# Expert blocks in order of arrival, the last batch's tail placed between blocks, and 24 of 32 output tiles summed inside the block loop

## The chip, the cores and the metric

The kernel runs on one core of one Trainium2 chip. The metric is the device time of one execution in microseconds (us). Times of the kernel before: 820.97 us, the median of 3 runs (819.49 to 823.91).

## The reference, cut to what matters

For 8 batches of 512 tokens with 256 features: a modulated layernorm, a causal attention, a second modulated layernorm, and a mixture of 32 experts of which each token takes 6, with a shared expert beside them.

```python
h = layernorm(x) * (1 + ca) + sa
x = x + ga * attn(h)                       # per batch, causal, 512 keys
h = layernorm(x) * (1 + cb) + sb
topk_idx, tw = route(h)                    # 6 of 32 experts per token
routed = sum over e of combine[:, e] * ((silu(h @ g_e.T) * (h @ u_e.T)) @ dn_e.T)
shared = (silu(h @ sg.T) * (h @ su.T)) @ sd.T
x = x + gb * (routed + shared)
```

## The kernel before

**Batches.** `run_batches` (L289) works through the 8 batches. While batch b is in attention, the routing, the shared expert and the placing of batch b - 1 run beside it ("late" work). Placing (`place`, L1106) gives each of a token's 6 choices a row in the expert's own area of `sorted_dram`; GpSimd writes the rows there with indirect DMAs (`scatter`, L500: 24 DMAs a batch, one per tile of 128 tokens and choice).

**Tail of the last batch.** The last batch has no next batch to hide behind. Its group choice, both halves of the shared expert (`share`, L623, L895, L1130, in PSUM banks 2 and 3), expert choice, ranks (`rank_of`, L644, `read_ranks`, L1095), placing, shared output (`share_out`, L635, then `gate_share`, `add_share`) follow in L755 to L763 on TensorE, L949 and L950 on ScalarE and L1296 to L1307 on VectorE. TensorE starts on the blocks only when `share_gated` says that the last shared output is through (L762).

**Tables and blocks.** The rows of each expert are cut into blocks of 128; 224 blocks in all. VectorE computes two tables of (expert, first row): the first (L1277 to L1285) holds full blocks that are sure before the last batch is placed (the first 136), the second (L1310 to L1321) the rest, computed before the first block's VectorE work. `run_blocks` (L323) then runs the same software pipeline on each engine, in turns of 8 blocks: the first turn unrolled, then two loops. For a block: SyncE loads its 128 rows (`load_rows`, L434, 8 buffers, so up to 8 blocks ahead); TensorE transposes them (`turn_rows`, L773); ScalarE copies (`copy_rows`, L951); TensorE multiplies with the expert's gate and up weights (`up`, L781), one block later; ScalarE applies silu (L958); VectorE reads where the results go (`read_dest`, L1330) and multiplies (`hidden`, L1341); TensorE transposes that two blocks later (`turn_hidden`, L791); ScalarE copies it (L964); TensorE multiplies with the down weights three blocks later (`down`, L802); VectorE copies the result out of PSUM (`copy_out`, L1350); GpSimd writes the 128 rows to `y_dram` with an indirect DMA (`scatter_outputs`, L528). A result buffer is used again 8 blocks later, once its DMA has landed. GpSimd writes the last batch's first 12 scatters before the blocks (L526) and the other 12 three at a time behind the results of blocks 0 to 3 (L538 to L541). SyncE also writes one block of zero rows behind each expert's last row, two per turn (L427 to L432).

**Output tiles.** After all blocks, `run_tiles` (L359) works through 32 tiles of 128 tokens in groups of 8: SyncE loads the 6 rows of each token (`load_outputs`, L367, 768 KB a tile, 8 buffers), TensorE sums four of them through the identity (`sum_rows`, L814) and VectorE does the rest in four steps (`pair`, `add_sum`, `gate`, `add_x`, L1360 to L1378); ScalarE issues the store (`store`, L973).

## Time and profile before

| | us |
|---|---|
| median of 3 runs | 820.97 |
| the profiled execution's own time | 821.71 |
| its span, first to last instruction | 819.9 |
| TensorE busy in the span | 732.5 (89%) |
| VectorE busy | 468.3 (57%) |
| GpSimd busy | 410.3 (50%) |
| ScalarE busy | 314.4 (38%) |

The mean granted TensorE clock was 0.966 of full speed and the DMAs moved 146.64 MB. "Busy" leaves out waits, semaphores, register work and DMA issues. Read the shares by stretch and not over the whole: the batches take up to about 316 us of the span, the last batch's tail up to 348, the blocks up to 740, and the output tiles the rest, and each of these has another limit.

### The profile page before, as it was taken

Reading aid. Unit: us, or ns where it says so; the run is one execution under the profiler, and the core shown is the slowest. Engines: PE = TensorE matmul, PEld = TensorE weight load, DVE = VectorE, ACT = ScalarE, POOL = GpSimd, SP = SyncE. Lnnn points to the kernel's source line nnn. Section 1 sums busy time; section 2 is a strip of 40 time slices with the busy share of each in tenths; the row PEclk is TensorE's granted clock in tenths of the full one; section 3 lists DMA queues with packets and bytes.
Section 4 is the critical chain, followed back from the end, with each engine's and each line's share of the span. In section 5 each row is a group of like instructions: output and inputs, shape, how many; then the busy total and the mean of one; then the engine's idle time right before and its main releaser. Section 6 shows DMA issues by size and latency. Waiting matters only on the chain.

```text
span 819.9 us, 19703 instructions
## 1 busy us (share of the span) xinstructions
PE 732.5 (89%) x3614; PEld 562.9 (69%) x3615; DVE 468.3 (57%) x1677; ACT 314.4 (38%) x955; POOL 410.3 (50%) x440
## 2 busy tenths in 40 slices
PE   3979989999989995677999999999999999985996
PEld 2665756566565764355888888888888888864764
DVE  3348586868586587652545545555454545543665
ACT  2343434343444432032444444444444444430000
POOL 1000747575756657467655656555665656560000
PEclk9999999999999996888999999999999999996999
DMA  4696323232322227455565756566565555417997
GB/s 156 206 358 200 123 77 122 85 122 84 122 75 108 100 84 277 135 175 190 181 206 182 218 180 215 184 207 188 181 188 155 158 153 148 139 38 302 409 417 305
DMA packets 85182, 146.64 MB, mean 179 GB/s; under 512 B 13827, under 2 KB 67485, under 8 KB 84896
## 3 DMA queue, kind: packets, MB, share of 16 engines
q1 hardware_dynamic: 60576, 87.02, 33.3%
q0 software_dynamic: 19968, 55.09, 18.3%
q10 hardware_dynamic: 4608, 4.20, 1.5%
q8 instruction: 11, 0.18, 0.1%
q14 instruction: 19, 0.16, 0.1%
HBM read 81.85 MB, written 68.59 MB: 183 GB/s over the span
## 4 chain that ended last, share of the span: by engine, by line
PE 68%; DVE 9%; DMA 6%; ACT 5%; issue 4%; POOL 1%; DVEq 0%; SPq 0%; ACTq 0%; POOLq 0%
PE bank L786 23%; PE bank L807 12%; PE bank L777 6%; PE bank L631 5%; DMA gu_s<-y_dram 5%; PE bank L598 3%; PE bank L796 3%; PE bank L686 3%; PE bank L640 3%; PE bank L818 3%; ACT dn_s L833 3%; PE bank L588 2%; PE bank L740 2%; PE bank L662 1%; PE bank L731 1%
## 5 line engine op out<-in xcount | busy, mean ns | idle before, releaser
L534 POOL DMA_INDIRECT y_dram<-h,place x224 | 220.4, 984 | 145.9 <-DVE place L1338 114.9
L508 POOL DMA_INDIRECT sorted_dram<-rows,pos x192 | 186.4, 971 | 184.2 <-issue 131.7
L786 PE MATMUL bank<-gu_s,V 128*128 x896 | 233.9, 384 | 0.0
L786 PEld LDWEIGHTS bank<-gu_s,V 128*128 128x128 f32 x896 | 155.1, 193 | 12.3 <-issue 0.3
L807 PE MATMUL bank<-dn_s,h2T 128*128 x448 | 137.6, 389 | 0.1
L956 ACT COPY V<-bank 128x256 f32<-128x256 f32 x224 | 83.3, 372 | 91.2 <-PE bank L777 90.6
L962 ACT ACTIVATE h2T<-bank 128x128 f32<-128x128 f32 x224 | 62.1, 277 | 113.4 <-PE bank L786 112.9
L1352 DVE COPY h<-bank 128x256 f32<-128x256 f32 x224 | 93.4, 417 | 1.3 <-PE bank L807 1.2
L807 PEld LDWEIGHTS bank<-dn_s,h2T 128*128 128x128 f32 x448 | 68.1, 192 | 20.7 <-issue 5.7
L818 PE MATMUL bank<-gu_s,ident 128*128 128x256 f32 x256 | 63.8, 399 | 15.6 <-DMA gu_s<-y_dram 15.4
L1347 DVE SCALAR_TENSOR_TENSOR h2T<-h2T,rows,bank 128x128 f32<-128x128 f32 x112 | 38.9, 347 | 63.8 <-ACT h2T L962 63.0
L796 PE MATMUL bank<-ident,h2T 128*128 128x128 f32 x224 | 61.9, 276 | 11.0 <-DVE h2T L1347 11.0
L818 PEld LDWEIGHTS bank<-gu_s,ident 128*128 128x128 f32 x256 | 48.1, 196 | 31.2 <-DMA gu_s<-y_dram 25.2
L631 PE MATMUL bank<-h2T,sgu_s 128*128 128x512 f32 x128 | 60.1, 613 | 3.9 <-DVE sh L1139 3.9
L968 ACT COPY h2T<-bank 128x128 f32<-128x128 f32 x224 | 58.3, 260 | 11.9 <-PE bank L796 11.9
L1347 DVE SCALAR_TENSOR_TENSOR h2T<-h2T,hT,bank 128x128 f32<-128x128 f32 x84 | 29.2, 347 | 45.0 <-ACT h2T L962 44.1
L686 PE MATMUL bank<-V,dn_s 128*128 128x256 f32 x160 | 43.5, 415 | 11.7 <-ACT dn_s L914 11.7
L686 PEld LDWEIGHTS bank<-V,dn_s 128*128 128x128 f32 x160 | 30.8, 205 | 21.8 <-ACT dn_s L914 13.3
L796 PEld LDWEIGHTS bank<-ident,h2T 128*128 128x128 f32 x224 | 31.8, 142 | 20.1 <-DVE h2T L1347 12.9
L631 PEld LDWEIGHTS bank<-h2T,sgu_s 128*128 128x128 f32 x128 | 23.7, 196 | 31.1 <-issue 24.1
L777 PE MATMUL bank<-ident,rows 128*128 128x128 f32 x224 | 43.1, 274 | 1.5 <-DVE sh L1148 1.4
L833 ACT ACTIVATE dn_s<-xs,shift,rs_y 128x256 f32<-128x256 f32 (+1 forms) x64 | 33.1, 592 | 24.0 <-DVE shift L1021 24.0
(178 smaller groups left out, 942.0 us busy)
## 6 DMA issues: line engine op xcount, KB each, us to landing
gu_s<-y_dram SPq DMA_DIRECT2D x32, 768.0 KB, 9.3
rows<-sorted_dram SPq DMA_DIRECT2D x112, 152.0 KB
hT<-sorted_dram SPq DMA_DIRECT2D x84, 152.0 KB
gu_s<-guT SPq DMA_DIRECT2D x2, 4096.0 KB, 28.3
sorted_dram<-pad SPq DMA_DIRECT2D x33, 152.0 KB
KT<-sorted_dram SPq DMA_DIRECT2D x28, 152.0 KB
xs<-x SPq DMA_DIRECT2D x8, 512.0 KB, 7.3
out<-xs ACTq DMA_DIRECT2D x32, 128.0 KB, 9.5
```

What stands on the lines that cost most here:

```text
L508: g.indirect_dma_start(out=sorted_dram[:, :], out_offset=bass.IndirectOffsetOnAxis(ap=pos[p][:, t, j:j + 1].bitcast(U32), axis=0), in_=row ...
L534: g.indirect_dma_start(out=y_dram[:, :], out_offset=bass.IndirectOffsetOnAxis(ap=dest[n][:, 0:1].bitcast(U32), axis=0), in_=yb[n], in_offs ...
L631: last = mm(bank[2 + n][:], sgu_s[:, k, SI * n + P * c:SI * n + P * (c + 1)], h2T[:, k, :], start=(k == 0), stop=(k == KD - 1))
L686: last = mm(attended_in(i)[:, 0:D], pT_s[i % 2][:, P * j:P * (j + 1)], V[:, j, :], start=(j == 0), stop=(j == i))
L777: last = nc.tensor.transpose(bank[n % 2][:, P * k:P * (k + 1)], xg[n][:, P * k:P * (k + 1)], ident[:])
L786: last = mm(bank[2 + n % 2][:, 0:2 * I], xgT[n % 2][:, P * k:P * (k + 1)], gu_s[:, k, bass.ds(e, 1), :].rearrange("p a n -> p (a n)"), sta ...
L796: nc.tensor.transpose(bank[4 + n % 2][:, 0:P], hs[n % 2], ident[:]).then_inc(hs_turned, 1)
L807: mm(bank[6 + n % 2][:, 0:D], hsT[n % 2], dn_s[:, bass.ds(e, 1), :].rearrange("p a n -> p (a n)"), start=True, stop=True).then_inc(y_mm, 1)
L818: last = mm(bank[k][:, 0:D], ident[:], y_row[k][j], start=(j == 0), stop=(j == PE_ROWS - 1))
L956: copy(xgT[n % 2], bank[n % 2][:, 0:D]).then_inc(xgT_ready, 1)
L1347: v.scalar_tensor_tensor(out=hs[n % 2], in0=sg[n % 2], scalar=xg[n][:, bass.ds(WEIGHT + e, 1)], in1=bank[2 + n % 2][:, I:2 * I], op0=ALU.m ...
L1352: v.tensor_copy(yb[n], bank[6 + n % 2][:, 0:D]).then_inc(y_ready, 1)
```

## The change

`first_table` now covers blocks of batches 0 to 5 (80 blocks) and is computed on VectorE at the end of attention of batch 6; every block of the table is ordered by batch first and expert second. The second table holds the other 144 blocks. The last batch's second shared half uses banks 4 and 5; its ranks, placing, shared output (four pieces) and the second table (eleven steps) are handed out one per block between blocks 4 and 31 (`between`). GpSimd spreads the last batch's 24 scatters over blocks 5 to 62. Zero rows are written four per turn over 8 turns. `copy_out` moves from VectorE to ScalarE. From block 128 on, each turn of 8 blocks also loads two output tiles (SyncE, at blocks 3 and 6 of its turn, which runs ahead), sums them on VectorE alone in five steps each, spread over blocks 0 to 6, and stores them (ScalarE, at block 7): 12 turns, 24 tiles. The last 8 tiles are summed after the blocks as before. Cut to its core (`second_table` calls the helpers of `first_table` over 8 batches, one or two to a step):

```diff
-    SURE = ((B - 1) * S * TOP_K - E * (P - 1)) // P // XG * XG
-    SLOTS = 2 * E + 1
+    LEVELS = B - 2
+    FULL = (LEVELS * S * TOP_K - E * (P - 1)) // P // XG * XG - 4 * XG
+    HEAD, PAD_TURN, PADS = 4, 2, 4
+    TABLE_AT, TABLE_TURNED = 13, 29
+    RANKS_AT, PIECES_AT = 1, 5
+    done_by = lambda b: max(FULL + E, (b + 1) * S * TOP_K // P + E)
+    TILES = 2
+    FIRST_SUM = 16
+    HALF_TURNS = NT // TILES
+    SUMMED = (BLOCKS // XG - FIRST_SUM) // HALF_TURNS
+    assert NH == 2 and E == PADS * (FULL // XG - PAD_TURN) and E == 1 << 5 and P == 1 << 7
+    assert all(done_by(b) <= XG * (FIRST_SUM + HALF_TURNS * b - 2) for b in range(SUMMED))
+    assert FIRST_SUM + HALF_TURNS * SUMMED == BLOCKS // XG and FULL < XG * FIRST_SUM
...
+        row_bufs = [rows[0][:].rearrange("p t r -> p (t r)")[:, D * j:D * (j + 1)] for j in range(TILES)]
...
-        def run_blocks(eng, stages, skew, begin_turn=None, later=None):
+        def run_blocks(eng, stages, skew, head, begin_turn=None, later=None, between=None, in_turn=None):
             deep = max(skew)
...
-            begin_turn = begin_turn or (lambda q: None)
-            begin_turn(0)
-            for r in range(XG):
-                one(r, 0, r)
-            for turns in ((1, SURE // XG), (SURE // XG, BLOCKS // XG)):
-                if turns[0] > 1 and later:
-                    later()
-                with eng.Fori(*turns) as q:
+            for q in range(head):
+                begin_turn(q)
+                for k in range(XG):
+                    one(XG * q + k, q, k)
+                    between(XG * q + k)
+            with eng.Fori(head, FULL // XG) as q:
+                begin_turn(q)
+                for k in range(XG):
+                    one(XG * q + k, q, k)
+            later()
+            with eng.Fori(FULL // XG, FIRST_SUM) as q:
+                begin_turn(q)
+                for k in range(XG):
+                    one(XG * q + k, q, k)
+            with eng.Fori(0, SUMMED) as b:
+                for half in range(HALF_TURNS):
+                    q = HALF_TURNS * b + (FIRST_SUM + half)
                     begin_turn(q)
                     for k in range(XG):
                         one(XG * q + k, q, k)
+                        in_turn(b, half, k)
             if deep:
                 begin_turn(BLOCKS // XG)
             for r in range(BLOCKS, BLOCKS + deep):
...
+        LEFT = NT * SUMMED
...
+            for k in range(YT + len(stages) - 1):
+                for s, stage in enumerate(stages):
+                    if 0 <= k - s < YT:
+                        stage(LEFT + k - s, k - s)
+        yt_early = [shared[:], ga_all[:, 2:8, :].rearrange("p b d -> p (b d)")]
+        assert TOP_K * D == KD * 2 * SI + KI * D and B >= 8
+        def outputs_of(n):
+            return y_dram[bass.ds(n * (P * TOP_K), P * TOP_K), :].rearrange("(p j) d -> p (j d)", j=TOP_K)
...
             for p in (0, 1):
-                sp.wait_ge(scattered[p], 16 * NT * TOP_K * ((B - p) // 2))
+                sp.wait_ge(scattered[p], 16 * NT * TOP_K * (LEVELS // 2))
+            sp.wait_ge(scored, NT * B)
             sp.wait_ge(table_loaded, 1)
...
+                if isinstance(i, int) and i == 6:
+                    sp.wait_ge(attended, NT * B)
+                if isinstance(i, int) and i == 7:
+                    sp.wait_ge(share_hidden, KI * B)
...
+            def load_tile(b, half, k):
+                if k not in (3, 6):
+                    return
+                j = (3, 6).index(k)
+                if j == 0:
+                    for n in range(XG):
+                        sp.wait_ge(y_scattered[n], 16 * (HALF_TURNS * b + half + FIRST_SUM - 2))
+                        apart(sp)
+                sp.wait_ge(tile_free[j], HALF_TURNS * b + half + 1)
+                apart(sp)
+                sp.dma_start(yt_early[j], outputs_of(NT * b + TILES * half + j)).then_inc(tile_loaded[j], 16)
+            run_blocks(sp, [load_rows], [0], PAD_TURN, first_rows_of_turn, last_rows_and_table, in_turn=load_tile)
             for n in range(XG):
                 sp.wait_ge(y_scattered[n], 16 * (BLOCKS // XG))
             for k in range(YT):
-                load_outputs(sp, k, k)
-            with sp.Fori(1, B * NT // YT) as m:
-                for k in range(YT):
-                    sp.wait_ge(out_ready, YT * (m - 1) + k + 1)
-                    apart(sp)
-                    load_outputs(sp, YT * m + k, k)
+                sp.dma_start(yt[k], outputs_of(LEFT + k)).then_inc(y_loaded[k], 16)
             sp.wait_ge(out_stored, 16 * B * NT)
         @block.gpsimd
...
-            scatter(B - 1, (B - 1) % 2, range(NT // 2))
+            LAST_AT = {PIECES_AT + c * 5 // 2: c for c in range(NT * TOP_K)}
+            assert max(LAST_AT) < FULL - 2 * XG
...
+                if isinstance(i, int) and i in LAST_AT:
+                    c = LAST_AT[i]
+                    scatter(B - 1, (B - 1) % 2, [c // TOP_K], [c % TOP_K])
+            run_blocks(pool, [scatter_outputs], [0], FULL // XG - 1)
         @block.tensor
...
+                if not more:
+                    pe.wait_ge(table_ready, 1)
+                    turn_table(bank[6], range(1))
...
             pe.wait_ge(share_gated, B - 1)
             share(B - 1, 0)
-            pe.wait_ge(table_ready, 1)
-            turn_table(bank[6], range(NH))
-            share(B - 1, 1)
-            rank_of(B - 1)
-            share_out(B - 1)
-            pe.wait_ge(share_gated, B)
+            pe.wait_ge(o_scaled, NT * B)
+            share(B - 1, 1, to=4)
             pe.wait_ge(table_loaded, 1)
+            pe.wait_ge(h2_ready, 2 * B)
+            pe.wait_ge(esig_ready, B)
             pe.wait_ge(experts_loaded, 16 * KD)
             pe.wait_ge(down_loaded, 16 * 3)
...
+                rest = bank[6 + n % 2][:, D:2 * D]
+                if isinstance(i, int) and i == RANKS_AT:
+                    rank_of(B - 1, rest[:, 0:NT * E], rest[:, NT * E:NT * E + E])
+                if isinstance(i, int) and i == RANKS_AT + 2:
+                    pe.wait_ge(rank_read, B)
+                if isinstance(i, int) and 2 <= i - PIECES_AT < NT + 2:
+                    pe.wait_ge(piece_gated, i - PIECES_AT - 1)
+                if isinstance(i, int) and 0 <= i - PIECES_AT < NT:
+                    share_tile(i - PIECES_AT, rest).then_inc(share_down, 1)
                 mm(bank[6 + n % 2][:, 0:D], hsT[n % 2], dn_s[:, bass.ds(e, 1), :].rearrange("p a n -> p (a n)"),
...
+            def copy_out(i, q, n, at):
+                act.wait_ge(y_mm, i + 1)
+                if not (isinstance(i, int) and i < XG):
+                    act.wait_ge(y_scattered[n], 16 * q)
+                apart(act)
+                copy(yb[n], bank[6 + n % 2][:, 0:D]).then_inc(y_ready, 1)
+            def store_sums(b, half, k):
+                if k == XG - 1:
+                    for j in range(TILES):
+                        act.wait_ge(out_ready, NT * b + (TILES * half + j + 1))
+                        apart(act)
+                        store_tile(act, NT * b + (TILES * half + j))
+            run_blocks(act, [copy_rows, silu, copy_hidden, copy_out], [0, 1, 2, 3], 1, in_turn=store_sums)
...
+            def first_table():
+                dve.wait_ge(rank_read, LEVELS)
+                apart(dve)
+                count_rows(LEVELS, 0)
+                count_blocks(LEVELS)
+                new_blocks(LEVELS)
+                first_of(LEVELS)
+                count_first_table(LEVELS)
+                find_entry(LEVELS * E, 0)
+                find_row(LEVELS * E)
+                write_column(0, 0)
+                dve.sem_inc(table_ready, 1)
...
+                if not more:
+                    take_table(1, bank[6], range(1), 0, FULL)
                 if late:
                     add_share(b - 1)
+                if isinstance(b, int) and b == B - 2:
+                    first_table()
...
             choose_groups(B - 1, lambda: share(B - 1, 0))
-            take_table(1, bank[6], range(NH), 0, SURE)
...
+            def gate_piece(t):
+                dve.wait_ge(share_down, B + t)
+                dve.wait_ge(y_ready, PIECES_AT + t + 1)
+                dve.wait_ge(share_added, B - 1 + t)
+                v.tensor_tensor(piece, bank[6 + (PIECES_AT + t) % 2][:, D:2 * D], gb_all[:, B - 1, :], ALU.mult
+                                ).then_inc(piece_gated, 1)
+                dve.wait_ge(piece_gated, t + 1)
+                tile = xs[:, NT * (B - 1) + t, :]
+                v.tensor_tensor(tile, tile, piece, ALU.add).then_inc(share_added, 1)
...
+            def last_batch(r):
+                if r == RANKS_AT + 3:
+                    rest = bank[6 + RANKS_AT % 2][:, D:2 * D]
+                    dve.wait_ge(y_ready, RANKS_AT + 1)
+                    read_ranks(B - 1, rest[:, 0:NT * E], rest[:, NT * E:NT * E + E])
+                    dve.wait_ge(rank_read, B)
+                    v.tensor_copy(base_i[:], hist[:, B, :]).then_inc(base_ready, 1)
+                elif r == RANKS_AT + 4:
+                    place(B - 1, (B - 1) % 2)
+                elif 0 <= r - PIECES_AT - 4 < NT:
+                    gate_piece(r - PIECES_AT - 4)
+                elif r >= TABLE_AT:
+                    second_table(r - TABLE_AT)
+                if r == TABLE_TURNED + 2:
+                    take_table(2, bank[4 + (TABLE_TURNED + 1) % 2], range(1, NH + 1), FULL, BLOCKS)
...
+            def sum_tiles(b, half, k):
+                def halve(j):
+                    dve.wait_ge(tile_loaded[j], 16 * (HALF_TURNS * b + half + 1))
+                    apart(dve)
+                    some = TOP_K // 2 * D
+                    v.tensor_tensor(yt_early[j][:, 0:some], yt_early[j][:, 0:some], yt_early[j][:, some:2 * some], ALU.add
+                                    ).then_inc(tile_halved, 1)
...
+                def finish(j):
+                    dve.wait_ge(tile_paired, NT * b + (TILES * half + j + 1))
+                    apart(dve)
+                    v.tensor_tensor(total[j], yt_early[j][:, 0:D], yt_early[j][:, 2 * D:3 * D], ALU.add
+                                    ).then_inc(tile_summed, 1)
+                    dve.sem_inc(tile_free[j], 1)
...
+                if k == 0:
+                    halve(0)
+                elif k == 1:
+                    pair(0)
+                    finish(0)
+                elif k == 2:
+                    halve(1)
+                elif k == 3:
+                    gate(0)
+                    pair(1)
+                elif k == 4:
+                    add_x(0)
+                    finish(1)
+                elif k == 5:
+                    gate(1)
+                elif k == 6:
+                    add_x(1)
...
+            run_blocks(dve, [load_expert, read_dest, hidden], [1, 1, 1], HEAD, later=second_table_there,
+                       between=last_batch, in_turn=sum_tiles)
```

## Rows read from the trace of the kernel before

**Rows 1.** Busy time by stretch: us, PE, PEld, DVE, ACT, POOL, PEclk, DMA share, GB/s.

```profile
402.00:731.00 329.00, 328.99 (x1799) 274.40 (x1798) 166.43 (x599) 160.77 (x599) 197.22 (x202) 1.00 0.58 175
610.00:731.00 121.00, 121.00 (x664) 101.12 (x663) 61.21 (x221) 59.25 (x221) 71.99 (x74) 1.00 0.49 143
743.00:820.00 77.00, 63.76 (x256) 48.14 (x256) 45.91 (x128) 0.00 (x0) 0.00 (x0) 0.94 0.95 381
```

**Rows 2.** Timeline, last blocks and output tiles: start, us, engine, line.

```profile
730.67 0.38 PE L777 MATMUL bank<-ident,KT 128*128 128x128 f32 x2
742.27 4.28 SPq L369 DMA_DIRECT2D gu_s<-y_dram  x8
764.31 0.75 DVE L1378 TENSOR_TENSOR xs<-xs,gu_s 128x256 f32 x2
816.46 0.75 DVE L1378 TENSOR_TENSOR xs<-xs,gu_s 128x256 f32 x2
```

**Rows 3.** Timeline, the last batch's tail up to the first blocks.

```profile
331.75 0.28 DVE L1058 TENSOR_REDUCE gs<-sfc 128x32 f32<-128x128 f32 x1
331.89 3.70 PE L631 MATMUL bank<-h2T,sgu_s 128*128 128x512 f32 x8 [1.80 <-DVE sh L1139]
336.26 0.69 DVE L1136 SCALAR_TENSOR_TENSOR th<-th,bank 128x512 f32<-128x512 f32 x1 [0.96 <-ACT th L898]
339.23 0.23 DVE L1093 TENSOR_SCALAR sel<-struck 128x128 bf16<-128x128 f32 x1
340.95 0.42 DVE L1113 TENSOR_TENSOR_SCAN chosen_so_far<-sel 128x128 f32<-128x128 bf16 x1
343.64 0.17 DVE L1128 TENSOR_SCALAR pos<-p 128x24 int32<-128x24 f32 x1
347.88 0.96 PE L777 MATMUL bank<-ident,rows 128*128 128x128 f32 x4 [1.38 <-DVE sh L1148]
354.74 0.15 DVE L1274 TENSOR_SCALAR table_r<-row_f 128x1 f32<-128x1 f32 x1
356.32 0.35 DVE L1347 SCALAR_TENSOR_TENSOR h2T<-h2T,rows,bank 128x128 f32<-128x128 f32 x1 [0.17 <-issue]
356.73 0.48 PE L796 MATMUL bank<-ident,h2T 128*128 128x128 f32 x1 [5.65 <-DVE h2T L1347]
```

**Rows 4.** Timeline, GpSimd's two kinds of scatter in the first blocks.

```profile
366.87 1.00 POOL L534 DMA_INDIRECT y_dram<-h,place  x1 [0.30 <-DVE h L1352]
368.18 0.96 POOL L508 DMA_INDIRECT sorted_dram<-rows,pos  x1 [0.30 <-issue]
```

**Rows 5.** Waits of VectorE, 348 to 402 us: who for whom, total, times, longest.

```profile
DVE place L1338 <- DMA y_dram<-h,place: 9.0, 4, 5.1
```

**Rows 6.** Timeline around the start of the last batch but one's late work, and a shared output.

```profile
288.16 0.44 DVE L1053 TENSOR_SCALAR esig<-esig 128x128 f32<-128x128 f32 x1 [6.14 <-ACT esig L943]
305.35 3.62 PE L640 MATMUL bank<-sdn_s,sh 128*128 128x256 f32 x16
```

**Rows 7.** Timeline, one block in the steady loop.

```profile
504.95 0.38 PE L777 MATMUL bank<-ident,hT 128*128 128x128 f32 x2
505.42 0.42 DVE L1352 COPY h<-bank 128x256 f32<-128x256 f32 x1
506.04 0.27 PE L796 MATMUL bank<-ident,h2T 128*128 128x128 f32 x1
506.58 0.38 PE L777 MATMUL bank<-ident,KT 128*128 128x128 f32 x2
506.78 0.35 DVE L1347 SCALAR_TENSOR_TENSOR h2T<-h2T,hT,bank 128x128 f32<-128x128 f32 x1 [0.59 <-ACT h2T L962]
```

**Rows 8.** One line each: the scatters, the stores, the landing of the output tiles' loads.

```profile
L508 POOL DMA_INDIRECT sorted_dram<-rows,pos x192: 956/960/1470, 80.7 to 380.9; - x192
L372 ACTq DMA_DIRECT2D out<-xs x32: 345/366/396, 755.7 to 817.8; - x32
DMA to landing us min/median/max: 4.4/9.3/13.9
```

382 lines of the change are left out of this document (204 added, 178 removed).

## The prediction, made before the run

> **What bounds the kernel now.** I read the busy time by stretch first. From 402 to 731 us TensorE is busy without a gap at full clock: 1799 recorded matmuls, 9 to a block, are 200 blocks in 329 us, 1.645 us a block [rows 1]. There VectorE (166 of 329 us) and ScalarE (161) are half idle. From 743 on the DMA share is 0.95 at 381 GB/s: the output tiles are bound by loads that could not start before the last block's results were written. So the block loop is TensorE's, the end is the DMAs', and what the change can win lies at the two seams.
>
> The seam at the end is in the timeline: the last block's transposes are at 730.67, the first tile's load is issued at 742.27, the eighth tile's last addition ends at 764.31 + 0.75 = 765.1, the thirty-second's at 816.46 + 0.75 = 817.2 [rows 2].
>
> The seam at the head needs a ruler. Counted back from 730.67 at 1.645 a block, block 0 should have begun at 730.67 - 223 x 1.645 = 363.8. It really began at 347.88 [rows 3], so the first blocks lost 15.9 us. The rows show where: TensorE stands 5.65 us until 356.73 because VectorE computes the second table until 354.9 and only then reaches its first block; afterwards GpSimd issues three scatters of the last batch (1.27 us apart) to one result (1.30 us) [rows 4], and VectorE waits 9.0 us for results to land [rows 5].
>
> **The end, -52.1 us.** 24 tiles leave it. The 8 that stay go as the first 8 do now, to 765.1, and then the 2.7 us from the last addition to the end of the span (819.9 - 817.2): 767.8 in place of 819.9.
>
> **The head, -16.7 us.** In the tail, TensorE's second shared half waits 1.80 us for VectorE until 331.89 and takes 3.70 [rows 3]; in banks 4 and 5 it waits for neither, so TensorE would reach block 0 by about 334. VectorE is later: from 331.75 to the end of the expert choice at 339.46, less the 0.96 us that it waits for ScalarE's tanh, is 6.75: 338.5. The first table, now at the end of batch 6's attention, is some 23 operations over 192 to 224 columns; at 0.2 to 0.45 us each I estimate 7.5 us, into a gap of 6.14 us [rows 6]. VectorE then has no gap up to the tail, so 1.4 us of it are on the path: 339.9. From the end of the second table (354.89) to the end of block 0's `hidden` passed 1.78 us, so block 0's hidden is done at 341.7, and the third pipeline step's transposes (`turn_hidden`) follow. These stand 1.09 us into a step (504.95 to 506.04) and two steps of 1.63 after block 0's start [rows 7]: the ruler's block 0 is at 337.3, not 363.8: -26.5.
>
> Against that:
> - Clock: after its wait the transposes took 0.48 and not 0.27 [rows 3, 7]; TensorE now waits some 4 us at the same place. One block at half speed: +1.5.
> - TensorE's work moves into the loop and does not vanish: 16 matmuls of the shared output, 3.6 [rows 6], ranks and table transposes at most 1: +4.6.
> - VectorE's pieces. With `copy_out` (0.42) gone, and 0.59 idle before `hidden` [rows 7] of which 0.2 is issue, a block has 0.8 us to spare, and TensorE takes hs about 0.3 us after it is ready. Placing is a chain from 340.95 to 343.81, 2.9 us in one block: 1.8 over. The second table's eleven steps come to 0.5 to 1.4 us (two or three operations of 256 columns at 0.42): about 2 over in all. Together +3.7; bounds 0 (if the wait for ranks is covered) and 8.
>
> Sum -16.7. GpSimd: 3.5 scatters per 2.5 blocks are 4.5 us against 4.1 of TensorE; over 24 scatters it falls back by 9.6 us, and a result buffer is due again in six blocks, 9.9 us, less landing (5.1 us at most, the longest wait in [rows 5]). TensorE's own 8 us of additions in this stretch give GpSimd the time back, so I add nothing; without that cover it costs 4 us.
>
> **Inside the loop, +11 us.** ScalarE: 160.8 us over 200 blocks are 0.80 a block; the copy at VectorE's 0.42 makes 1.22 of 1.645. Nothing, TensorE covers it. Each turn, though, issues two stores on ScalarE at 0.37 us and some 0.1 of registers [rows 8], 0.9 in one block with 0.42 free; the next block's `copy_rows` and silu are queued behind them. Silu to `hidden` has about 0.3 to give: 0 to 0.5 a turn, I take 0.25: +3 over 12 turns.
>
> VectorE's sums: two 128x256 additions take 0.75 [rows 2], so each beyond the first 0.33; 768 columns about 1.0. Every block gets 1.0 or less against 0.8 plus 0.3. Nothing, while the tile is there.
>
> The tile's load is the doubtful term, as `hidden` of the following blocks is queued behind VectorE's wait for it, and TensorE behind `hidden`. SyncE is released by `hidden` of a block 8 back; tile 0 is issued about 5.4 us before VectorE comes to it, tile 1 about 4.6 (four blocks less SyncE's nine waits; three blocks). No row shows such a load amid block traffic. Lower bound: the lone first one landed in 4.4 [rows 8]. At 381 GB/s over 0.95, full rate is about 400: 768 KB take 2.0 us, the rest, 2.4, is fixed. In the late blocks the DMAs are busy 0.49 at 143 GB/s [rows 1], leaving 0.51: 2.0 / 0.51 + 2.4 = 6.3. If rate rather than busy share is what is left (257 GB/s), 5.5. So tile 1 comes 0.9 to 1.7 late, less 0.3 to spare: 0.6 to 1.4 a turn. I take 0.7, near the lower end as the nearest row is the lone load: +8 over 12 turns; bounds 0 and 20. SyncE's block loads queued behind have six blocks in hand.
>
> Left at nothing: two zero-row writes more per turn (0.33 us of SyncE's queue each, in 13 us), and the first table's transposes (TensorE idle then). That rows might not be written when a tile is loaded is excluded: SyncE waits for the scatters.
>
> **Sum.** 821.7 (the profiled execution; span 819.9 and 1.8 around it) - 52.1 - 16.7 + 11 = 763.9. That execution is 0.7 above the median: **763 us**. 0.5%, some 4 us, is about what a measurement of this kernel can tell from no change.
>
> **Rivals.**
> 1. *The head gives little.* GpSimd falls back, buffers come late, or the spread-out VectorE chains cost their upper bound, +8 +4: about 775. For it: GpSimd is at the limit on paper. Chance 0.14.
> 2. *Tile loads late.* With several tiles outstanding the median landing is 9.3 us [rows 8]: 3.9 late for tile 0 and 0.8 more for tile 1, 4.4 a turn after the spare: 53 us in place of 8, 808; halfway 785. Against it: only two tiles are outstanding here, not eight. Chance 0.10.
> 3. *Slower than before.* The same place, beyond the point where waits eat everything: to pass 825 they need 5.8 us a turn, a landing of 10.7 us. At 13.9, the longest [rows 8], it would be 9.0 a turn, 108 us: 863. It takes block loads, scatters and tiles to saturate the queue together; a share of 0.49 [rows 1] and 0.35 more (1.8 MB of tiles and stores at 400 GB/s in 13.2 us) don't. Chance 0.05.
> 4. *VectorE and GpSimd block each other.* If each of the sums (two SBUF inputs, 2.7 us a tile) held GpSimd for its length, a turn would need 8 x 1.30 + 5.4 = 15.8 us of GpSimd against 13.2: 2.6 x 12 = 31, 794. Against it: GpSimd's 192 scatters ran beside just such VectorE work, median 960 ns, minimum 956 [rows 8]. Chance 0.03.
>
> The rule behind the fourth is the Trainium skill's, "SBUF — State Buffer", Who interferes with whom: a VectorE instruction with two SBUF inputs contends with GpSimd's reads, the pair being an exclusive lock. By it alone the sum would be 794; the same page infers that descriptor generation needs the write side, which `tensor_tensor` leaves free, and the 956 and 960 agree with that.
>
> **Chances and range.** Forecast 0.66 (748 to 776), rival 1 0.14, 2 0.10, 3 0.05, 4 0.03, better than 748 0.02. The range takes the forecast, rival 1 and the mild half of rival 2: 747 to 789. Only rival 3 is slower, 0.05; no case sits within 0.5%, 0.01 for a mix; faster 0.94.
>
> **What would show it.** Block 0's steady ruler near 347; TensorE gapless from about block 35 to 128; in the waits, VectorE for tile loads near 8 us; ScalarE at 1.2 us a block; last block to end of span about 37 us. Wrong would be: TensorE waiting on `hidden` in every turn beyond 1 us, GpSimd gapless past block 70, or a slower block between 80 and 128, which would mean that `copy_out` is not free.

## The result, and the profile after

The changed kernel takes **790.0 us**, the median of 4 runs (787.1 to 794.0), against 820.2 for the kernel before (819.1 to 823.9): a ratio of 0.9627, with a 95% interval of 0.9575 to 0.968. The forecast was 763 with 747 to 789. The direction was right; a good 27 us of the expected gain did not come. The profiled execution took 790.49 us.

The page of the changed kernel, its span and busy times:

```profile
span 788.7 us, 19489 instructions
...
PE 699.9 (89%) x3422; PEld 523.3 (66%) x3423; DVE 415.8 (53%) x1471; ACT 380.6 (48%) x1179; POOL 414.6 (53%) x437
```

Its busy time by stretch (stretch, its length, then each engine's busy time with its instructions, the granted clock, the DMA share, GB/s): the first blocks, two steady stretches, the blocks with sums in them, the end.

```profile
333.00:402.00 69.00, 60.77 (x304) 46.50 (x304) 33.10 (x137) 34.73 (x121) 39.02 (x41) 0.98 0.54 170
402.00:480.00 78.00, 76.87 (x409) 62.20 (x408) 22.63 (x91) 50.01 (x182) 58.97 (x61) 1.00 0.74 240
480.00:540.00 60.00, 59.97 (x328) 49.79 (x327) 18.19 (x73) 39.46 (x145) 36.30 (x37) 1.00 0.59 179
540.00:755.00 215.00, 199.18 (x994) 151.72 (x994) 109.36 (x341) 121.49 (x443) 111.87 (x111) 1.00 0.71 229
763.00:788.00 25.00, 16.39 (x64) 13.76 (x64) 11.59 (x32) 0.00 (x0) 0.00 (x0) 0.81 0.75 294
```

TensorE was gapless in the late blocks of the kernel before [rows 1]. It still is from 480 to 540, but from 540 to 755 it is busy 199 of 215 us, and waits are what fills the rest.

To say where, I read the start of every block's gate and up multiplication from the timeline. The first and the last of the kernel before (L786), and of the changed kernel (L840):

```profile
348.87 0.48 PE L786 MATMUL bank<-gu_s,V 128*128 x1
...
732.29 0.38 PE L786 MATMUL bank<-gu_s,V 128*128 x1
```

```profile
332.73 1.13 PE L840 MATMUL bank<-gu_s,V 128*128 x4 [0.67 <-ACT V L1025]
...
754.66 1.03 PE L840 MATMUL bank<-gu_s,V 128*128 x4
```

Undisturbed blocks follow each other at 1.63 us in both traces. "Lost" is what a stretch takes beyond that:

| us | before | after | difference | forecast |
|---|---|---|---|---|
| first multiplication | 348.9 | 332.7 | -16.1 | |
| lost, blocks 0 to 31 | 16.6 | 18.5 | +1.9 | |
| lost, blocks 31 to 80 | 1.2 | 4.4 | +3.2 | |
| lost, blocks 80 to 127 | 0.8 | 0.7 | -0.1 | |
| head, sum of these | | | **-11.1** | -16.7 |
| lost, blocks 127 to 223 | 1.4 | 34.9 | **+33.5** | +11 |
| last multiplication to end of span | 87.6 | 34.0 | **-53.6** | -52.1 |
| all | | | -31.2 | -57.8 |

**The end** went as its rows before suggested [rows 2]: eight loads at 763.36, first sum at 767.78, last addition at 785.55 + 0.75, end at 788.7. From the timeline of the changed kernel:

```profile
763.36 0.82 SPq L514 DMA_DIRECT2D gu_s<-y_dram  x2
...
767.78 1.22 PE L884 MATMUL bank<-gu_s,ident 128*128 128x256 f32 x2 [8.82 <-DMA gu_s<-y_dram]
...
785.55 0.75 DVE L1580 TENSOR_TENSOR xs<-xs,gu_s 128x256 f32<-128x256 f32 x2
```

**Inside the loop** three things stand out. The groups of instructions from 540 to 755 us (busy time and mean ns of one, then the idle time ahead of them and what ended it), of VectorE's first step of a tile and of ScalarE's copy of a block's rows:

```profile
L1509 DVE TENSOR_TENSOR ga_all<-ga_all 128x768 f32<-128x768 f32 x12 | 11.5, 958 | 15.3 <-DMA ga_all<-y_dram 15.3
L1509 DVE TENSOR_TENSOR shared<-shared 128x768 f32<-128x768 f32 x12 | 11.4, 952 | 1.1 <-DMA shared<-y_dram 1.1
...
L1025 ACT COPY V<-bank 128x256 f32<-128x256 f32 x110 | 42.0, 381 | 15.0 <-PE bank L840 10.4 <-PE bank L829 4.5
```

VectorE waits 15.3 us for the second tile of a turn (in `ga_all`), 1.1 for the first (in `shared`). ScalarE's copies stand behind 15.0 us of idle time. That is put down to TensorE, but TensorE had long been done: the timeline around the seam of two turns shows what was in front of the copy.

```profile
595.69 1.05 ACTq L409 DMA_DIRECT2D out<-xs  x2
...
596.45 0.33 SPq L506 DMA_DIRECT2D ga_all<-y_dram  x1
...
597.27 0.37 ACT L1025 COPY V<-bank 128x256 f32<-128x256 f32 x1 [1.52 <-PE bank L829]
...
597.78 1.13 PE L840 MATMUL bank<-gu_s,V 128*128 x4 [0.67 <-ACT V L1025]
...
600.50 0.42 DVE L1521 TENSOR_TENSOR rows<-shared 128x256 f32<-128x256 f32 x1
...
601.85 0.15 DVE L1436 TENSOR_SCALAR place<-hT 128x1 int32 x1 [0.93 <-issue]
...
603.71 0.96 DVE L1509 TENSOR_TENSOR ga_all<-ga_all 128x768 f32<-128x768 f32 x1 [1.15 <-DMA ga_all<-y_dram]
```

Two stores hold ScalarE's queue from 595.69; the copy comes at 597.27 after 1.52 us of idling, and TensorE waits for it. The second tile is issued at 596.45 and there at 603.71: 7.26 us, of which VectorE waited 1.15. Over the 12 turns this load takes 6.1 to 8.2 us, and its lead, the time from its issue until VectorE asks for it, is 5.4 to 6.2. After two sums of one tile in one block (the second starts at 600.50) VectorE idles 0.93 us before the next `read_dest` (L1436), and the profile shows nothing that it waits for ("issue"). That is the longest of the 12 turns; the others show 0.52 to 0.63.

**In the head**, TensorE reaches the first `turn_hidden` at 338.09, after 3.15 us of waiting for VectorE, and the granted clock from 338 to 342 us is 0.62, a mean between its two levels (2.4 and 1.2 GHz):

```profile
338.09 0.33 PE L852 MATMUL bank<-ident,h2T 128*128 128x128 f32 x1 [3.15 <-DVE h2T L1445]
```

Further on, the timeline of VectorE shows a step of the second table, with the next block's `read_dest` behind it:

```profile
370.70 0.42 DVE L1265 TENSOR_TENSOR routing<-routing 128x256 f32<-128x256 f32 x1
371.16 0.69 DVE L1267 TENSOR_TENSOR_SCAN routing<-routing 128x256 f32<-128x256 f32 x1
372.64 0.15 DVE L1436 TENSOR_SCALAR place<-hT 128x1 int32 x1 [0.79 <-DVE routing L1267]
```

The two operations end at 371.85, the next one starts 0.79 us later. Such blocks take 1.8 to 2.7 us in place of 1.63.

### The profile page after: what moved, and what is told of

It reads as the page before. It is cut to its first block, busy times and chain, and to the rows that moved or that the text cites. A ratio compares the mean times of both kernels' runs of the same rounds, so it can differ in the third digit from the quotient of the medians.

```text
span 788.7 us, 19489 instructions
## 1 busy us (share of the span) xinstructions
PE 699.9 (89%) x3422; PEld 523.3 (66%) x3423; DVE 415.8 (53%) x1471; ACT 380.6 (48%) x1179; POOL 414.6 (53%) x437
## 4 chain that ended last, share of the span: by engine, by line
PE 57%; DMA 10%; DVE 10%; issue 6%; ACT 5%; DVEq 2%; SPq 1%; ACTq 1%; POOL 0%; POOLq 0%
PE bank L840 16%; PE bank L873 9%; DMA ga_all<-y_dram 8%; PE bank L680 6%; PE bank L829 4%; PE bank L745 3%; PE bank L687 3%; ACT dn_s L899 3%; PE bank L852 3%; PE bank L647 3%; PE bank L637 3%; PE bank L884 2%; PE bank L803 2%; PE bank L721 2%; DVE h2T L1445 2%
## 5 line engine op out<-in xcount | busy, mean ns | idle before, releaser
L584 POOL DMA_INDIRECT y_dram<-h,place x224 | 224.1, 1001 | 169.5 <-ACT h L1045 69.9
L840 PE MATMUL bank<-gu_s,V 128*128 x896 | 232.8, 383 | 6.2 <-ACT V L1025 6.2
L840 PEld LDWEIGHTS bank<-gu_s,V 128*128 128x128 f32 x896 | 153.5, 191 | 20.6 <-issue 8.9
L873 PE MATMUL bank<-dn_s,h2T 128*128 x448 | 142.5, 400 | 0.1
L1045 ACT COPY h<-bank 128x256 f32<-128x256 f32 x224 | 83.7, 374 | 71.0 <-PE bank L873 69.8
L1025 ACT COPY V<-bank 128x256 f32<-128x256 f32 x224 | 84.9, 379 | 16.5 <-PE bank L840 10.4
L852 PE MATMUL bank<-ident,h2T 128*128 128x128 f32 x224 | 63.8, 285 | 20.2 <-DVE h2T L1445 19.6
L680 PE MATMUL bank<-h2T,shared 128*128 128x512 f32 x128 | 58.9, 604 | 2.9 <-DVE sh L1224 2.9
L1445 DVE SCALAR_TENSOR_TENSOR h2T<-h2T,KT,bank 128x128 f32<-128x128 f32 x84 | 29.2, 347 | 34.1 <-ACT h2T L1031 24.0
L680 PEld LDWEIGHTS bank<-h2T,shared 128*128 128x128 f32 x128 | 23.5, 194 | 29.6 <-issue 23.9
L721 PE MATMUL bank<-KT,hT 128*128 128x128 f32 (+3 forms) x128 | 39.9, 441 | 0.0
L974 ACT ACTIVATE dn_s<-bank,negmax 128x128 f32<-128x128 f32 (+3 forms) x32 | 16.9, 534 | 42.2 <-DVE negmax L1335 42.2
L1436 DVE TENSOR_SCALAR place<-KT 128x1 int32 x84 | 12.9, 154 | 39.4 <-issue 34.8
```

Source lines behind the costliest of these rows:

```text
L584: g.indirect_dma_start(out=y_dram[:, :], out_offset=bass.IndirectOffsetOnAxis(ap=dest[n][:, 0:1].bitcast(U32), axis=0), in_=yb[n], in_offs ...
L680: last = mm(bank[to + n][:], sgu_s[:, k, SI * n + P * c:SI * n + P * (c + 1)], h2T[:, k, :], start=(k == 0), stop=(k == KD - 1))
L840: last = mm(bank[2 + n % 2][:, 0:2 * I], xgT[n % 2][:, P * k:P * (k + 1)], gu_s[:, k, bass.ds(e, 1), :].rearrange("p a n -> p (a n)"), sta ...
L852: nc.tensor.transpose(bank[4 + n % 2][:, 0:P], hs[n % 2], ident[:]).then_inc(hs_turned, 1)
L873: mm(bank[6 + n % 2][:, 0:D], hsT[n % 2], dn_s[:, bass.ds(e, 1), :].rearrange("p a n -> p (a n)"), start=True, stop=True).then_inc(y_mm, 1)
L1025: copy(xgT[n % 2], bank[n % 2][:, 0:D]).then_inc(xgT_ready, 1)
```

## The experiments

All runs are read with the same ledger. "Places" divide the loss of blocks 128 to 223 by the position of the block in its turn of 8, summed over 12 turns: in the changed kernel, places 0 and 1 stand behind ScalarE's two stores, place 2 behind the first tile's first step, place 3 behind VectorE's double step of the first tile, 4 and 5 behind the second tile's first step, 6 behind a block with one step of each tile.

| run | first | 0-31 | 31-80 | 127-223 | places 0, 1 | 2 | 3 | 4, 5 | 6 | 7 | end | median us |
|---|---|---|---|---|---|---|---|---|---|---|---|---|
| the changed kernel | 332.7 | 18.5 | 4.4 | 34.9 | 12.2 | 0.7 | 4.7 | 14.7 | 2.5 | -0.2 | 34.0 | 790.0 |
| sums after the blocks | 331.6 | 16.7 | 4.2 | 0.5 | 0.8 | 0.0 | 0.0 | -0.1 | 0.0 | -0.2 | 86.3 | 807.3 |
| second tile one block earlier | 333.6 | 18.8 | 4.4 | 22.4 | 11.9 | 1.2 | 4.6 | 2.9 | 1.5 | -0.1 | 33.4 | 777.3 |
| stores by SyncE | 333.4 | 16.9 | 4.3 | 33.2 | 0.6 | 0.0 | 4.6 | 26.3 | 2.0 | -0.3 | 34.0 | 785.5 |
| both | 336.8 | 18.8 | 4.3 | 12.6 | 0.7 | 1.8 | 5.2 | 2.8 | 2.1 | -0.1 | 33.0 | 769.3 |
| both, second tile two blocks earlier | 337.1 | 17.2 | 4.4 | 9.0 | 0.5 | 1.2 | 5.5 | 0.9 | 1.0 | -0.1 | 33.9 | 766.8 |
| sums regrouped, alone | 337.0 | 18.6 | 4.4 | 33.4 | 11.9 | 0.2 | 0.0 | 18.2 | 1.8 | 1.0 | 33.3 | 792.9 |
| all three | 331.6 | 17.0 | 4.3 | 7.6 | 1.3 | 2.1 | 0.5 | 1.3 | 1.1 | 1.0 | 33.3 | 762.0 |
| stores split, second tile two blocks earlier | 333.0 | 18.7 | 4.2 | 14.5 | 2.3 | 2.0 | 5.2 | -0.1 | 0.5 | 4.6 | 33.8 | 767.5 |
| table one step a block | 332.9 | 14.2 | 4.1 | 35.7 | 12.4 | 1.9 | 3.9 | 16.5 | 1.1 | -0.2 | 34.3 | 786.9 |
| scatters early | 333.5 | 19.5 | 4.6 | 35.9 | 12.4 | 0.1 | 4.8 | 17.1 | 1.8 | -0.3 | 33.4 | 791.2 |
| all three, and the table | 333.6 | 14.1 | 4.6 | 7.2 | 1.6 | 1.2 | 0.7 | 2.3 | 1.1 | 0.1 | 33.2 | 758.9 |

The first multiplication comes anywhere from 331.6 to 337.1 although nothing ahead of it differs. It goes with the clock granted to TensorE: of the five stretches of 60 us before 300 us, three have a mean granted clock of 0.97 in the three late runs (336.8 to 337.1), one in the runs at 332.7 to 333.6, and none in the two at 331.6. The first stretch of a late run ("both, second tile two blocks earlier") and of an early one ("all three"):

```profile
0.00:60.00 60.00, 40.39 (x178) 28.58 (x180) 22.88 (x92) 21.04 (x42) 3.33 (x21) 0.97 0.69 229
```

```profile
0.00:60.00 60.00, 40.39 (x190) 29.39 (x191) 22.87 (x92) 21.83 (x43) 3.34 (x21) 1.00 0.71 236
```

So a profiled run carries up to 5 us that no edit explains, and the median of 4 a part of that; an edit worth less is judged by the ledger.

### No sums in the loop

```diff
-            with eng.Fori(0, SUMMED) as b:
...
+            with eng.Fori(FULL // XG, BLOCKS // XG) as q:
...
+            with eng.Fori(0, B * NT // YT) as m:
```

> No tile is summed while blocks run: all 32 are summed after the blocks, as in the kernel before; tables, order of blocks, pieces of the tail, the copies on ScalarE stay. Theory: the three parts add up. The 33.5 us lost in blocks 127 to 223 go, and the end of 87.6 us comes back for that of 34.0: 790.5 - 33.5 + 53.6 = 810.6, which is 10 to 11 us below the kernel before: what the head is worth. Rival: the loss of the late blocks was not the sums' but that of the copies on ScalarE or of the later table; then the late blocks stay slow and the time is 825 to 845. Second rival: the head gives nothing by itself, about 820.

Measured: 807.3 (ratio 0.9858, 0.9809 to 0.9908). The late blocks lose 0.5 us. In the busy time by stretch of this run TensorE is gapless there, with ScalarE doing the copies and the later table in use:

```profile
480.00:520.00 40.00, 40.00 (x219) 33.20 (x218) 12.05 (x49) 26.42 (x97) 24.05 (x25) 1.00 0.58 178
600.00:640.00 40.00, 40.00 (x221) 33.52 (x220) 12.04 (x48) 26.67 (x99) 23.68 (x26) 1.00 0.56 172
```

So the whole loss of the late blocks comes with the sums, their loads and stores; the copies on ScalarE cost nothing by themselves; and the head alone is worth 14 us by the medians (821.2 - 807.3). VectorE's `hidden` and the next `read_dest` in this run, with no sum between them, start 0.85 us apart, 0.49 of it idle:

```profile
602.66 0.35 DVE L1424 SCALAR_TENSOR_TENSOR h2T<-h2T,hT,bank 128x128 f32<-128x128 f32 x1 [0.49 <-ACT h2T L1017]
603.51 0.15 DVE L1415 TENSOR_SCALAR place<-hT 128x1 int32 x1 [0.49 <-issue]
```

### The second tile's load one block earlier

```diff
-                if k not in (3, 6):
+                if k not in (3, 5):
```

> Only the load of the second tile of a turn moves, from SyncE's step 6 of the turn to its step 5, one block of 1.63 us earlier. Theory, a fixed shortage of lead: in the profile of the changed kernel VectorE waits 1.15 to 1.46 us in a turn for this tile and the blocks behind that place lose 14.5 us in 12 turns; 1.63 us more of lead removes the wait. VectorE's wait for the second tile falls from 15.3 us to under 3, and the time falls by about 12, to 778. Rival, the DMAs are full in this stretch (busy share 0.7 to 0.8): a load issued earlier lands as much earlier as the other traffic lets it, and the first tile, now closer to it, comes late in its place; the wait falls by less than half and the time by 5 us or less.

Measured: 777.3 (ratio 0.9466, 0.9436 to 0.9496), 12.8 below the changed kernel; the ledger says 12.4. VectorE's waits from 530 to 750 us of this run (us in total, times, longest), and one turn of its timeline:

```profile
DVE ga_all L1509 <- DMA ga_all<-y_dram: 2.8, 3, 1.4
DVE shared L1509 <- DMA shared<-y_dram: 0.9, 1, 0.9
```

```profile
594.22 0.33 SPq L506 DMA_DIRECT2D ga_all<-y_dram  x1
...
602.12 0.95 DVE L1509 TENSOR_TENSOR ga_all<-ga_all 128x768 f32<-128x768 f32 x1
```

Now 7.9 us lie between issue and use, and there is no wait. The wait was a shortage of lead, not of DMA: the first theory stands.

### The stores by SyncE, and then both edits

```diff
+            for n in range(LEFT):
+                sp.wait_ge(out_ready, n + 1)
+                store_tile(sp, n)
...
-            def store_sums(b, half, k):
```

> The 24 stores of early tiles leave ScalarE's turns; SyncE issues them behind its last block load. All else stays. Theory: two stores on ScalarE at the end of a turn hold its queue 1.5 us ahead of the copies of the next block, and the blocks at the seam of a turn lose 12.5 us in 12 turns; without them this loss goes, less a little for 24 stores (6 MB of reads and writes) beside the last blocks: the time falls by 9 to 12 us, to 778 to 781. Rival: the seam of a turn loses its time to VectorE's last addition of a tile or to the loop's branch, and the stores only fill idle time: less than 3 us.

Measured: 785.5 (ratio 0.9555, 0.9498 to 0.9612): only 4.5 below the changed kernel, neither the 9 to 12 of the theory nor the rival's under 3. Yet the stall at the seam did come from the stores: places 0 and 1 fell from 12.2 to 0.6, and the idle time ahead of ScalarE's copy from 15.0 to 0.7. What the stores gave was taken by the second tile. ScalarE's group and VectorE's wait in this run:

```profile
L1028 ACT COPY V<-bank 128x256 f32<-128x256 f32 x110 | 41.5, 378 | 0.7
```

```profile
DVE ga_all L1505 <- DMA ga_all<-y_dram: 21.1, 10, 2.8
```

Places 4 and 5 grew from 14.7 to 26.3, by 11.6 of the 11.6 gained. The load is issued a number of blocks ahead; the stall at the seam lay between its issue and its use, and was part of its lead. The same turn as above shows it: the tile is issued and lands at the same times, but VectorE waits 2.47 us for it in place of 1.15.

```profile
596.45 0.33 SPq L506 DMA_DIRECT2D ga_all<-y_dram  x1
603.69 1.00 DVE L1505 TENSOR_TENSOR ga_all<-ga_all 128x768 f32<-128x768 f32 x1 [2.47 <-DMA ga_all<-y_dram]
```

Over the 12 turns the median lead falls from 5.8 to 4.7 us. So the gain must appear once the lead is there:

> Both edits at once: second tile loaded one block earlier, stores taken from ScalarE's turns to SyncE after its last block load. Alone they gave 12.8 and 4.5 us. Theory, the stalls of one turn are in series and one lead covers them: with the stores gone the seam lost 0.6 us in place of 12.2, but the blocks behind the second tile lost 26.3 in place of 14.7, as the load is issued a fixed number of blocks ahead and the seam's stall had been part of its lead. Now 26.3 us are 2.2 a turn, of which 1.63 more lead takes 1.63: 6.7 us stay, with 6.6 for the other places; the late blocks lose 13 in place of 33, and the time is 766. Rival: the two gains are independent and add up to 17.3, 772.7. Second rival: with the stores gone the loads are bound by the DMAs' rate, and the tile is late however early it is issued: 775 or more.

Measured: 769.3 (ratio 0.9361, 0.9316 to 0.9406); the late blocks lose 12.6 us, for 13 expected from stalls in series. The time lies between the two expectations, with a first block that came 4 us later than in the changed kernel's profile (336.8 against 332.7). By the ledger the stores' removal is worth 1.7 us without the earlier load (34.9 to 33.2), and 9.8 with it (22.4 to 12.6). VectorE's waits in this run:

```profile
DVE ga_all L1505 <- DMA ga_all<-y_dram: 2.7, 5, 1.1
DVE shared L1505 <- DMA shared<-y_dram: 2.0, 2, 1.3
```

One block earlier still, `(3, 4)` in place of `(3, 5)`:

> As the kernel with both edits, and the second tile loaded one block earlier again (SyncE's step 4 of the turn). Theory: the lead is then enough, the rest of the wait for the second tile (6.7 us by the sum before) falls below 1.5, and the time is 760. Rival: SyncE reaches that step before VectorE has freed the buffer, waits there with its block loads behind it, and no lead is gained: within 2 us of the kernel with both edits.

Measured: 766.8 (ratio 0.9343, 0.9317 to 0.937). Places 4 and 5 fall to 0.9, as the theory wanted, but there were only 2.8 left to win: the loss goes from 12.6 to 9.0, 3.6 us for the expected 6.

### VectorE's steps regrouped

```diff
                 elif k == 1:
                     pair(0)
-                    finish(0)
...
                 elif k == 3:
-                    gate(0)
+                    finish(0)
                     pair(1)
                 elif k == 4:
-                    add_x(0)
+                    gate(0)
                     finish(1)
                 elif k == 5:
+                    add_x(0)
                     gate(1)
```

> The ten steps of VectorE's sums are grouped anew so that no block has two steps of which the second waits for the first (before: the two last additions of tile 0 together in block 1); three of the seven blocks hold two steps, of different tiles. Theory: a block with two dependent steps overruns, since the second waits for the first one's end and writes; the blocks behind these places lose 4.7 + 2.5 us in 12 turns in the changed kernel, and 4 to 7 us are won. The wait for the second tile stays (15 us). Rival: any second step overruns the 0.3 us that VectorE has to spare, dependent or not; then as much is lost as before, and the time changes by less than 2 us.

Measured: 792.9 (ratio 0.9651, 0.9618 to 0.9683), no gain. Place 3 went from 4.7 to 0.0, but the second tile's from 14.7 to 18.2. I took that for the same hand-over as with the stores (the median lead falls from 5.8 to 5.2 us), and tried it where the tile is early:

> As the last one, and VectorE's ten steps grouped so that no block has two dependent ones (alone that made the 4.7 us of this place go to 0, but the wait for the second tile grew by 3.5, and the time stayed). Theory: with the tile early enough nothing takes the gain up, and 4 to 5 us are won: 755 to 756. Rival: what VectorE gives up in one block it loses in the next, whatever the order: within 2 us of the kernel without the regrouping.

Measured: 762.0 (ratio 0.9302, 0.9281 to 0.9323), 4.9 below the run without the regrouping; but 5.5 us of their profiled runs lie ahead of the first block. In the late blocks the loss goes from 9.0 to 7.6, by 1.4, as it did alone (34.9 to 33.4, 1.5): place 3 gives 5.0, the other places take 3.6 back. So the rival was right about the net gain, but not about its reason. Place 3, behind two steps of which the second waits for the first, had lost 0.46 us a turn; the three blocks that now hold two independent steps (places 5, 6 and 7) lose 2.4 us in 36 blocks, 0.07 each. The gain went elsewhere: 1.1 us to place 7, whose block had held one step, 0.8 to places 0 and 1, 0.9 to place 2, where the first tile came late in three turns, and 0.4 to places 4 and 5. Why the first tile came late there is left open.

### The stores on ScalarE, but in two blocks

```diff
-                if k not in (3, 6):
+                if k not in (3, 4):
...
-                if k == XG - 1:
-                    for j in range(TILES):
...
+                if k in (5, 7):
+                    j = (5, 7).index(k)
```

> The changed kernel with the second tile loaded two blocks earlier, and the two stores of a turn still on ScalarE but in two blocks (5 and 7 of its turn) in place of both in block 7. Theory, it is the length of the hold in one block: two stores with what follows them delay the next copy of rows by 1.6 us, of which 0.6 is to spare and 1.0 a turn is lost; one store delays it by 0.8 and loses 0.2. The 12 us of the seam become 3 to 5 in all, in two places, and the time is 767 to 769. Rival: each store costs its 0.5 us wherever it stands; the 12 us are only spread, and the time is 775 to 777.

Measured: 767.5 (ratio 0.9354, 0.9331 to 0.9378). The stores now cost 2.3 (places 0 and 1) and 4.6 (place 7), 6.9 in place of 12, with 0.4 left there once they are gone (0.5 and -0.1): the hold in one block decides, with more left than the 3 to 5 expected. From the timeline of ScalarE, a single store and the copy behind it, idle for 0.77 us and not 1.52:

```profile
575.45 0.63 ACTq L409 DMA_DIRECT2D out<-xs  x1
576.26 0.37 ACT L1025 COPY V<-bank 128x256 f32<-128x256 f32 x1 [0.77 <-PE bank L840]
```

### The second table, one operation a block

```diff
-    HEAD, PAD_TURN, PADS = 4, 2, 4
-    TABLE_AT, TABLE_TURNED = 13, 29
+    HEAD, PAD_TURN, PADS = 6, 2, 4
+    TABLE_AT, TABLE_TURNED = 13, 44
...
-                    second_table(r - TABLE_AT)
+                    next(links, None)
```

> The changed kernel with the second table's eleven steps of two or three dependent operations cut into 25 of one, one per block from block 13 to 37; nothing else moves (the table is handed over at block 46 in place of 31, and needed at 80). Theory: a block has room for one more VectorE operation but not for two; the 7.8 us that blocks 14 to 24 lose to the table fall to under 2, and the time falls by 5 to 7, to 784. Rival: GpSimd, which issues without a pause from 394 to 485 us, has been living on these stalls; it is as late at block 74 as before, blocks 31 to 80 lose 9 or 10 us in place of 4.4, and the time falls by less than 2.

Measured: 786.9 (ratio 0.9588, 0.956 to 0.9616). Blocks 14 to 25 lose 2.9 us in place of 7.8, blocks 25 to 38 lose 1.7 in place of 0.7: 3.9 won for 5 to 7 expected: with one operation a block these 24 blocks still lose 4.6 us, some 0.2 each. GpSimd did not take it back: blocks 31 to 80 lose 4.1, not 9. One more thing moves in this edit: 48 blocks are unrolled in place of 32 (`HEAD`). Blocks 31 to 48 lose 1.5 us in both runs, so the unrolling itself shows no effect.

### GpSimd's last scatters earlier

```diff
-            LAST_AT = {PIECES_AT + c * 5 // 2: c for c in range(NT * TOP_K)}
+            LAST_AT = {PIECES_AT + c * 7 // 4: c for c in range(NT * TOP_K)}
```

> The changed kernel with GpSimd's 24 scatters of the last batch spread over blocks 5 to 45 (one per 1.75 blocks) in place of 5 to 62 (one per 2.5). In the profile of the changed kernel GpSimd is idle for some 11 us between 352 and 394 us beyond its 0.3 us per scatter, and then issues without a pause to 485; blocks 31 to 80 lose 4.4 us there, where VectorE waits for results to land. Theory: that loss is GpSimd's lag, which begins when blocks run at 1.63 us with 1.4 scatters each; scatters that go in the slow blocks 5 to 24 use its idle time, the loss of blocks 31 to 80 falls below 2, and the time falls by 2 to 3, to 787.5. Rival: the lag is set by the rate in blocks 25 to 45, which is now 1.57 scatters a block, 2.0 us of GpSimd in 1.63 us: these blocks lose up to 0.4 us each, and the time is 790 to 796. Second rival: the waits come from the landing of single results in the DMA traffic, whatever GpSimd's lag: no change within 1 us.

Measured: 791.2 (ratio 0.964, 0.9615 to 0.9666), nothing won. But the loss moved with the scatters. By single blocks, 38 to 60 lose 4.0 (before the edit 1.6) and 60 to 80 lose 0.4 (2.5). Busy time by stretch, TensorE's first, of the changed kernel and of this run:

```profile
440.00:460.00 20.00, 19.99 (x108) 16.29 (x107) 5.76 (x24) 13.08 (x48) 15.43 (x16) 1.00 0.81 255
460.00:480.00 20.00, 19.51 (x102) 15.22 (x101) 5.78 (x23) 12.28 (x45) 15.13 (x17) 1.00 0.69 220
```

```profile
440.00:460.00 20.00, 19.20 (x101) 14.92 (x100) 5.41 (x23) 12.13 (x44) 15.12 (x17) 1.00 0.74 243
460.00:480.00 20.00, 19.94 (x111) 16.56 (x110) 6.11 (x25) 13.16 (x48) 11.97 (x13) 1.00 0.69 220
```

At 16 or 17 scatters in 20 us GpSimd has no pause ([rows 4] show them 1.3 us apart). TensorE loses its time late in such a stretch, in the changed kernel after 460 and in this run before; with 13 scatters it loses none. GpSimd's own pauses say the same: in the changed kernel it has none longer than 0.45 us from 410 to 485 us, when TensorE is at block 80; in this run none from 395 to 461, block 64. That speaks for GpSimd's lag and against single late landings. Why the lag costs the same 4 to 5 us whether the blocks ahead of it were slow or not is left open.

### All that was won, together

> All that won so far in one kernel: second tile loaded two blocks earlier, stores by SyncE after its last block load, VectorE's sums regrouped, the second table one operation per block. Theory, the loss of the table in blocks 15 to 31 (7.7 us, of which the fine table took 3.9) lies ahead of the late blocks and nothing there can take it up: 762.0 - 3.5 = 758 to 759. Rival: GpSimd, without those stalls, falls behind in blocks 31 to 80 after all: within 1 us of 762.

Measured: **758.9** (755.6 to 763.6; ratio to the kernel before 0.9259, 0.9211 to 0.9308), 31 us below the changed kernel and under both kernels, as expected. Its page, and its late blocks by stretch:

```profile
span 756.8 us, 19328 instructions
```

```profile
540.00:724.00 184.00, 183.03 (x976) 148.82 (x975) 106.92 (x337) 118.48 (x435) 110.25 (x109) 1.00 0.80 263
```

TensorE is busy 183.0 of 184 us with 24 tiles summed beside it.

## Why the prediction was wrong, by its steps

**The end, -52.1:** right, -53.6.

**The head, -16.7:** -11.1 was measured.
- The ruler. The 1799 recorded matmuls of [rows 1] are not all of them, so 1.645 us a block is too long: [rows 7] show 1.63, as the ledger does. Counted back at 1.63, block 0 of the kernel before belongs at 367.2 and not at 363.8, and the step's own terms make -20.1. Measured by that ruler it is -12.5 (the -11.1, and 1.4 that the table books under blocks 127 to 223): the terms missed by 7.6 us, and 3.4 us of error in the ruler hid part of it.
- Start [rows 3, 6]: better than forecast by 3.6. Block 0's `turn_hidden` comes at 338.09 and not at 341.7. The first table's 1.4 us were not on the path: VectorE still waits 6.46 and 4.78 us for ScalarE in the tail, the group choice begins at 330.29 and not at 331.75, and from there to the end of the expert choice it is 5.98 us and not 6.75.
- Clock, 1.5: blocks 2 and 3 took 2.70 and 2.58 us at the granted clock of 0.62, 2.0 lost. From block 6 on 19.0 us were lost, for 8.3 forecast:
- Placing, 1.8: 2.2. The four pieces of the shared output, 3.6 of TensorE's matmuls: 3.4, four blocks of 2.49 us.
- The second table, 2: **7.8**; with the placing 10.0, above the bound of 8. The step counted durations of operations (0.42) against 0.8 us to spare, and left out what each costs around it: the wait for its own result, and the next block's registers and waits. The row with 0.79 us between the scan and `read_dest` shows it; one operation a block halves the loss.
- GpSimd, 0 (4 without cover): **4.4** in blocks 31 to 80, where the kernel before lost 1.2. The sum gave GpSimd its time back from TensorE's additions "in this stretch"; these end at block 25, the scatters go on to block 62. It is of the size of the 4 us named without cover, and the run with early scatters moves it.

**Inside the loop, +11:** this is the step that failed: **+33.5**. The path was named rightly, but all three of its terms were too small.
- ScalarE's stores, 3 (0.25 a turn): **12.2**, 1.0 a turn, the most mis-sized term. The step took 0.9 us of issue, less 0.42 free, less 0.3 to give. In the trace the copy comes 1.58 us after the first store begins, 1.05 of it the two issues, and 1.0 of that is lost: the slack was about as guessed, the hold was not. An issue was priced at the 0.37 us of its own row at the end of the kernel before [rows 8], where nothing is queued behind it.
- VectorE's sums, 0: **7.2** (places 3 and 6). "1.0 or less against 0.8 plus 0.3" was wrong on both sides. Two additions of one tile do not take 0.75: the second, which waits for the first, starts 0.56 after it (599.94, 600.50), where independent ones start 0.33 apart (605.18, 605.51). And 0.4 us were to spare: without a sum VectorE takes 0.85 us from `hidden` to the next `read_dest`, idle time included (rows of the run without sums), and 0.37 from there to the next `hidden` (601.85, 602.22), 1.2 of 1.63.

```profile
599.94 0.42 DVE L1515 TENSOR_TENSOR shared<-shared 128x256 f32<-128x256 f32 x1
...
602.22 0.35 DVE L1445 SCALAR_TENSOR_TENSOR h2T<-h2T,hT,bank 128x128 f32<-128x128 f32 x1 [0.21 <-issue]
...
605.18 0.42 DVE L1528 TENSOR_TENSOR rows<-rows,gb_all 128x256 f32<-128x256 f32 x1
605.51 0.42 DVE L1515 TENSOR_TENSOR ga_all<-ga_all 128x256 f32<-128x256 f32 x1
```

- Tile loads, 8 (0 to 20): **14.7** for the second tile (places 4 and 5), 0.7 for the first (place 2). Two numbers were off, and that they nearly cancelled is luck. The landing was 7.26 us and not 5.5 to 6.3: nearer to the busy-share value than to the first load at the end of the kernel before [rows 8], which was the row I leaned on. The lead was 5.8 us and not 4.6, as the stall behind the stores lay in it. With the stores gone the lead is 4.7, as assumed, and the blocks lose 26.3, beyond the bound of 20. Also, the 0.3 us to spare were not there: VectorE waited 15.3 us and 14.7 were lost.
- The Trainium skill ("DMA: Bandwidth & Descriptors", Latency and other measured facts) puts the latency of HBM at 0.2 us on average and 2 at high load. The 2.9 us between 7.26 and 4.4 are more than that difference of 1.8, and no run here separates latency from queueing.
- And the terms were added as if independent. They share one lead: the run with the stores moved shows 11.6 us changing places inside one turn.

**The rivals.** The time fell where rival 2 had put it (785 to 808), but late tiles are 14.7 of the 33.5 only. Rival 1 came true in part: GpSimd fell back, and the table's chain cost its upper bound and more. Rival 4, VectorE blocking GpSimd, did not happen: GpSimd's instructions take 1.01 us each among the sums (111.87 for 111) and 0.98 just before (36.30 for 37), where a hold of 5.4 us a turn would add some 0.7 to each of eight. The Trainium skill's inference that the prediction gave beside it ("SBUF — State Buffer", Who interferes with whom: descriptor generation needs the write side, which `tensor_tensor` leaves free) agrees with these rows.

**What was to show it.** ScalarE at 1.2 us a block (39.46 us for the 37 blocks of 60 us, 1.1) and free copies in blocks 80 to 128 were right; the end of 37, counted from the last block's transposes, came as 35.7 (753.03 to 788.7); VectorE's tile wait of 8 came as 16.4; TensorE gapless from block 35 was wrong by 4; block 0's steady ruler came near 355 and not 347. Two of the signs of being wrong appeared: GpSimd gapless past block 70, and TensorE waiting, with more than 1 us lost behind the second tile in 9 of the 12 turns.

## What to carry to other kernels

Price a step that is slipped into a full loop by what it keeps its engine's next step waiting, not by its duration: two stores counted as 0.9 us kept ScalarE's next copy away for 1.6, and a second addition that waits for the first cost VectorE 0.56 us and not 0.33. Count the idle time that an iteration of the engine already has around its own operations before calling the rest free. A load issued a fixed number of iterations ahead has a lead that shrinks as the loop gets faster, so give it its lead first; only then does the removal of another stall in the loop show in the time. When an edit moves the time little, look at intervals by place in the loop before dropping it.
